# GpSimd halves its own value products before TensorE sums them, and TensorE sums them later in its order

**Profiler page.** One profiled execution on the slowest core, in us unless ns is written; L12 is line 12 of the kernel. 1 busy time (PEld: TensorE's weight loads), 2 busy tenths in 40 slices (PEclk: granted clock), 3 DMA queues, 4 the chain that ended last, 5 costly groups with the idle time before them and its releaser, 6 DMA issues.

```text
span 306.4 us, 6452 instructions
## 1 busy us (share of the span) xinstructions
PE 258.2 (84%) x1845; PEld 219.4 (72%) x1846; DVE 208.6 (68%) x446; ACT 183.6 (60%) x507; POOL 166.9 (54%) x120
## 2 busy tenths in 40 slices
PE   5988879999999999999998987410799999999950
PEld 4533758778787887787886867310699999999950
DVE  1531397897998989979989598180167777777740
ACT  2646266686685866767747241410478888888830
POOL 3003629369098596795985957741035555555550
PEclk9999799999999999999999999755599999999995
DMA  6930010100101103002010020244323343443310
GB/s 181 428 159 19 2 35 0 36 1 2 34 0 38 69 2 122 3 0 72 0 54 17 1 71 17 104 121 104 72 70 97 89 104 102 95 103 103 96 24 0
DMA packets 17285, 20.27 MB, mean 66 GB/s; under 512 B 2982, under 2 KB 14186, under 8 KB 17008
## 3 DMA queue, kind: packets, MB, share of 16 engines
q1 hardware_dynamic: 13680, 12.78, 15.1%
q0 software_dynamic: 2784, 6.33, 6.0%
q10 hardware_dynamic: 800, 0.90, 1.0%
HBM read 12.48 MB, written 7.97 MB: 67 GB/s over the span
## 4 chain that ended last, share of the span: by engine, by line
PE 36%; POOL 31%; issue 20%; DVE 4%; ACT 3%; DMA 2%; POOLq 1%; SPq 0%; ACTq 0%; DVEq 0%
POOL qk L348 13%; PE bank L579 12%; POOL av L365 11%; PE ps_zl L585 8%; POOL expert_rows L374 6%; PE bank L585 4%; PE bank L415 3%; PE bank L406 3%; DMA expert_rows<-rows,pos 2%; PE ps_e L574 2%; POOL qk L356 1%; PE bank L434 1%; PE ps_zl L510 1%; DMA zin<-expert_rows 1%; POOLq L337 1%
## 5 line engine op out<-in xcount | busy, mean ns | idle before, releaser
L348 POOL TENSOR_TENSOR qk<-kext 128x1792 f32<-128x1792 f32 x16 | 55.3, 3455 | 24.6 <-ACT kext L685 24.6
L393 POOL DMA_INDIRECT out_dram<-x2s,oid x39 | 38.3, 983 | 52.6 <-DVE x2s L1065 52.6
L406 PE MATMUL bank<-identg,av 128*128 128x128 f32 x512 | 60.4, 274 | 7.2 <-POOL av L365 4.8
L406 PEld LDWEIGHTS bank<-identg,av 128*128 128x128 f32 x512 | 56.2, 140 | 13.5 <-POOL av L365 6.7
L365 POOL TENSOR_TENSOR av<-e,kext 128x2048 f32<-128x2048 f32 x8 | 34.5, 4308 | 39.8 <-ACT e L709 39.8
L929 DVE TENSOR_TENSOR av<-ps_e,kext 128x2048 f32<-128x2048 f32 x24 | 54.8, 2282 | 0.2 <-ACT ps_e L703 0.2
L579 PE MATMUL bank<-zt,w1t 128*128 128x128 f32 x312 | 43.3, 284 | 0.7 <-ACT zt L790 0.7
L1054 DVE TENSOR_TENSOR av<-bank,b1t 128x512 f32<-128x512 f32 x39 | 27.0, 692 | 21.3 <-PE bank L579 21.3
L579 PEld LDWEIGHTS bank<-zt,w1t 128*128 128x128 f32 x312 | 39.7, 199 | 1.4 <-ACT zt L790 1.4
L374 POOL DMA_INDIRECT expert_rows<-rows,pos x32 | 31.3, 977 | 14.3 <-issue 8.4
L406 PEld LDWEIGHTS bank<-identg,qk 128*128 128x128 f32 x256 | 30.3, 147 | 6.1 <-issue 4.2
(11 more groups left out here) (137 smaller groups left out, 476.9 us busy)
## 6 DMA issues: line engine op xcount, KB each, us to landing
rest<-expert_rows SPq DMA_DIRECT2D x39, 65.0 KB
zin<-expert_rows SPq DMA_DIRECT2D x39, 64.0 KB
w1s<-in_w_dram SPq DMA_DIRECT2D x1, 2048.0 KB, 7.6
w2s<-in_w_dram SPq DMA_DIRECT2D x1, 2048.0 KB, 12.1
x_in<-in_xT_dram SPq DMA_DIRECT2D x7, 256.0 KB, 2.7
expert_rows<-tail SPq DMA_DIRECT2D x5, 129.0 KB, 4.2
out_dram<-x2s,oid POOLq DMA_INDIRECT x39
expert_rows<-tail ACTq DMA_DIRECT2D x4, 129.0 KB, 4.7
```

The costliest lines, as they stand in the source:

```text
L348: gp.tensor_tensor(dst, q, qo, ALU.mult).then_inc(s_qk_sb, 1)
L393: gp.indirect_dma_start(out_rows, bass.IndirectOffsetOnAxis(ap=oid[u][:, 0:1], axis=0), orow[u], None, bounds_check=T - 1, oob_is_err=Fals ...
L406: return mm(dst, src, ident, is_transpose=True, start=start, stop=stop)
```

**Starting point.**

- time: 305.06 us median of 3 runs (304.83 to 306.33)
- profiled execution: 308.15 us, its span 306.4 us
- PE (matmul) busy: 258.2 us (84%)
- DVE (VectorE) busy: 208.6 us (68%)
- ACT (ScalarE) busy: 183.6 us (60%)
- POOL (GpSimd) busy: 166.9 us (54%)
- chain that ended last: PE 36%, POOL 31%, issue 20%
- in that chain: POOL score products L348 13%, POOL value products L365 11%

**Reference program.**

```python
kx = modulated_linear(x, s, k_aff_w, k_aff_b, k_w, k_b)
kx = kx.reshape(B, N, H, D)          # H = 16 heads of D = 8
q = k = v = kx
scores = jnp.einsum('bnhd,bnjd->bnhj', q, k) / math.sqrt(D)
A = jax.nn.softmax(scores, axis=-1)
out = jnp.einsum('bnhj,bnjd->bnhd', A, v).reshape(B, N, F)
```

**Modification.** On GpSimd, the value products of sequence 3 signal a new semaphore; GpSimd waits for it, adds slots 8 to 15 of the tile to slots 0 to 7 in place, and only then signals TensorE. TensorE sums 8 slots of that sequence in place of 16. These value sums stood between those of sequences 1 and 2; they now stand behind those of sequence 2 and the next group's hidden product.

```diff
@@ last_value_products (GpSimd)
-                gp.tensor_tensor(av[k][:, :, :, :], w, vo, ALU.mult).then_inc(s_av_sb[k], 1)
+                gp.tensor_tensor(av[k][:, :, :, :], w, vo, ALU.mult).then_inc(s_av3_all, 1)
+                gp.wait_ge(s_av3_all, g + 1)
+                gp.tensor_tensor(av[k][:, 0:HALF, :, :], av[k][:, 0:HALF, :, :], av[k][:, HALF:H, :, :], ALU.add).then_inc(s_av_sb[k], 1)
@@ value_sums (TensorE)
-                for o in range(H):
+                n = HALF if k == G - 1 else H
+                for o in range(n):
                     last = turn(ps_av[:, k * P:(k + 1) * P], av[k][:, o, :, :].rearrange("p d h -> p (d h)"),
-                                start=o == 0, stop=o == H - 1)
+                                start=o == 0, stop=o == n - 1)
@@ the order of TensorE
                     value_sums(c, 1)
-                    value_sums(c, 3)
                     value_sums(c, 2)
                 if a < NG:
                     head_hidden(a)
                 if s == 0:
                     keep_busy(2, 512)
+                if 0 <= c < NG:
+                    value_sums(c, 3)
                 if 0 <= b < NG:
                     score_sums(b, 0)
```

More of the change, by code:

```diff
@@ L204, in adaln_attn_ffn @@
         s_attS_sb = sem("attS_sb")
+        s_av3_all = sem("av3_all")
         s_av_sb = [sem(f"av_sb{k}") for k in range(G)]
```

**Forecast.** A loop of waits through all engines was taken to set the pace; six turns, the seventh and the last group gave 7.2 + 2.0 - 0.6 = 8.6 us more, so 314 us, 8 times in 10 between 309 and 319.

**Effect.** Slower: a run takes 3.6% more time than it did.

| | before | after |
|---|---|---|
| time, median of 4 runs | 305.69 us (304.83 to 306.43) | 317.13 us (316.59 to 317.69) |
| ratio | | 1.0364, 95% interval 1.0324 to 1.0403 |
| span of the profiled execution | 306.4 us | 314.8 us |
| PE busy | 258.2 us | 251.3 us |
| POOL busy | 166.9 us | 185.5 us |

The kernel became slower by 11.4 us, and the seven turns of the attention loop grew by 11.3 us together. TensorE does less work, and the time still rises.

What follows compares the result with a forecast made beforehand.

Steps and rivals of the forecast that it cites:

- The loop and its slack: Attention stages: a loop through all engines sets the pace; TensorE's score sums have 1.0 us of slack against GpSimd's score products.
- The size of the addition: GpSimd's addition of 128x1024 between value products and next score products: estimated 2.1 us, 2.2 us with the new wait.
- six turns: Attention loop, six of the seven turns: score products end later, so each turn grows by 1.2 us.
- The seventh turn: Turn without hidden product: TensorE goes straight from value sums to score sums; nearly the whole addition shows, 2.0 us.
- The new place of the value sums: TensorE's value sums, moved back and shortened: this frees TensorE for time in which it then waits; no cost given.
- The last group: End of the attention loop: 2.2 us of addition against 24 transposes no longer following it (2.9 us): minus 0.6 us.
- The gain on the other side: Rival: TensorE's order sets the loop, addition hides in GpSimd's idle time; about 0.9 us less per group, 299 us; faster: 0.06.

**Why the prediction was right, and where its steps were off.**

Forecast were 314 us (309 to 319), slower; measured were 317.1 us against 305.7 us. The main cause is the one forecast: GpSimd works its instructions off in order, the addition stands in front of the next group's score products, and TensorE's score sums wait for those; each turn of the attention loop grew from 19.97 to 21.46 us. An addition of the same size that nobody reads, put at this place in the kernel before, gave 317.2 us; the same addition put behind the score products, where GpSimd idles, gave 304.9 us.

- **The loop and its slack: right.** The forecast said that a loop through all engines sets the pace and that TensorE's score sums have 1.0 us of slack against the score products. In the trace of after, these sums start as the score products end, and the idle time that they spend on GpSimd rose from 0.9 to 7.8 us over the kernel.
- **The size of the addition: too small.** It was estimated at 2.1 us, by a line through two GpSimd instructions of other sizes, and at 2.2 us with its wait. It measured 2.36 us, and 2.40 us lie between the end of the value products (132.74) and the start of the score products (135.14). The end of the score products moved back by 2.42 us against the start of the value products (7.75 us after it before, 10.17 us now). Each of six turns grew by 1.49 us, not by 1.2: of the difference, 0.2 us is the size of the addition, and 0.1 us lies with TensorE's sums, which start 0.05 us after the score products end and took 1.97 us where 1.91 us had been seen. The seventh turn, which has no hidden product, grew by 2.37 us (18.89 to 21.26), not by 2.0, and the seven together by 11.3 us (138.84 to 150.18), not by 9.2. The Trainium skill, GPSIMD Engine Reference, section 3.1, has an addition of two fp32 inputs with 2048 elements at 4497 ns; half of that, an estimate of 2.25 us for 1024, is nearer to the 2.36 us of the trace than the line through the two rows was.
- **The new place of the value sums: a cost that was left out, and stayed hidden.** The forecast said that moving the value sums back and shortening them frees TensorE for time in which it then waits, and put no cost to it. TensorE does wait (0.80 us ahead of the score sums), but the place is not free: behind the hidden product the value sums end later, and ScalarE's scaling, its relu, VectorE's scan and its division, each in the fixed order of its engine, push back VectorE's first reduction of the next scores. With the addition alone taken out, the kernel still took 311.9 us, and a turn 20.9 us; before, it was 19.97 us. This route (0.93 us a turn) runs beside that of the addition (1.49 us a turn), so the longer one decides and the two don't add: with the order alone taken back the time stayed at 317.7 us, and with both taken out it was 306.5 us. That the missing cost did not show in the time was luck: the addition's route happened to be the longer one.
- **The last group: wrong by a little.** Forecast were 0.6 us less, as 24 transposes would no longer follow the addition. From the last value products to ScalarE's scaling there were 8.22 us before (183.13 to 191.35) and 8.35 us after (192.60 to 200.95): none gained. In after, TensorE's sums of sequence 2 wait for VectorE's products until 197.91 us, and all 24 transposes stand behind those; the addition ends at 199.33 us, while they run.
- **The gain on the other side: too large.** For the case that the addition hides in GpSimd's idle time, the forecast named 0.9 us less per group, for 299 us. With the eight transposes taken away and nothing else changed (half the slots of one sequence are then left out of the sum), the kernel took 303.2 us (ratio 0.9916, 0.9874 to 0.9958), 0.41 us less a turn: VectorE's mix, for which the hidden product waits, takes over. With the order of the change nothing was left of this gain: 306.5 us without the addition and with the value sums right ahead of the hidden product, 311.9 us without the addition and with them behind it.

The terms as measured add up: 11.3 us for the seven turns and 0.1 us for the last group are 11.5 us (11.34 + 0.13), and the medians differ by 11.4 us. The terms come from one execution of each kernel, and the runs of before spread from 304.8 to 306.4 us, so that they agree to 0.1 us is closer than can be relied on.

**What to carry to other kernels.**

An engine that idles still has places where work is not free: ask what stands behind the new instruction in its order and who waits for that. Here 2.4 us of GpSimd's work cost 1.5 us a turn in front of the score products and nothing behind them. (That was an addition that nobody reads; whether the real one, for which the value sums wait, could stand behind them was not tried.) When two changes are made at once, look at every route that leads to the next join: a longer route can lie hidden beside the longest, and taking back only one of the two changes then gives back little or nothing.

**What the runs showed of the hardware.**

More elementwise work on GpSimd did not slow VectorE down. GpSimd was busy 166.9 us before and 185.5 us after, and VectorE 208.6 and 208.7 us; VectorE's value products took 2282 ns before, 2283 ns after and 2282 ns with the idle addition behind the score products. Single ones show it better: in before, the one at 39.44 us ran while GpSimd did nothing and took 2.29 us, and the one at 147.25 us ran beside GpSimd's value and score products from start to end and took 2.28 us. These products read one input from PSUM and one from SBUF. The Trainium skill, SBUF — State Buffer, section "Who interferes with whom", says that a VectorE instruction with at most one SBUF input, outside the two-port modes, doesn't contend with GpSimd; the 2.29 us alone and 2.28 us beside GpSimd's products agree.

GpSimd's time per element was not the same in its three kinds of instruction: the addition took 2.31 ns per element (2363 ns for 1024), the score products 1.92 (3442 for 1792) and the value products 2.10 (4309 for 2048). They differ in size, operation and operands at once, and no run separates these. That the addition works in place is not the reason: the idle addition, from one tile into another, took as long (2.36 and 2.37 us).
